# Spectral convolution and Walsh-Hadamard layer: rows in fewer, wider matmuls, the second image's modes in three parts, and x tiles issued earlier

## The chip, the cores and the metric

One Trainium2 chip, all 8 cores, two images per core (16 images in all). The metric is the device time of one launch in microseconds, that of the slowest core.

## The reference

The input x is 16 x 64 x 256 x 256, float32. Layer 0 is a Fourier layer with a local path, then a group norm; layer 1 is a Walsh-Hadamard layer with a residual:

```python
x_ft = rfft2(x)                                    # per channel
top = einsum('bixy,ioxy->boxy', x_ft[:, :, :16, :16], w1)      # complex, per mode (x, y)
bot = einsum('bixy,ioxy->boxy', x_ft[:, :, 256-16:, :16], w2)
x_spec = irfft2(out_ft)                            # out_ft is zero but for top and bot
x_loc = einsum('oi,bixy->boxy', conv_w, x) + conv_b
h = group_norm(gelu(x_spec + x_loc + x), 32 groups) * gn_w + gn_b
f = fwht(fwht(h, axis=-1), axis=-2)                # Walsh-Hadamard over w, then h
f = einsum('oc,bchw->bohw', Wq, f)                 # quaternion mixing of channels
f = sign(f) * max(abs(f) - T, 0)
y = ifwht(ifwht(f, axis=-1), axis=-2) + h
```

## The kernel before

Everything is float32 on matrices of 128 partitions. The program has two blocks, `modes` and `images`; each engine's instructions are written out in order, with semaphores between the engines.

**`modes`** (both images together). SyncE loads x in 16 groups of 8 channels, 2 MB each (`x_modes`), eight per image. VectorE folds each group (line 361), TensorE transforms along h (line 233), ScalarE copies (line 311), TensorE transposes (line 252), VectorE copies the columns (line 372). After an image's last group, `along_w` transforms along w (line 267): 33 frequencies, 2 x 2 matmuls each, in three PSUM banks (`K_BANKS`). `copy_spectrum` on ScalarE copies each bank to `raw` (line 320), `make_modes` on VectorE turns `raw` into `kept_modes` (lines 396 to 408), and ScalarE writes a negated copy (line 334). For the second image all of this follows the last x group, one after the other, for all 32 mode rows at once. Meanwhile ScalarE's queue loads the mode weights, eight chunks of 2 MB (line 314); the last three are issued at about 128 us.

Then TensorE mixes channels per mode row: q = 0 to 31, eight matmuls each (line 293), into four PSUM slots in turn; ScalarE copies each (line 346), SyncE stores four q at a time in four transfers (`store_modes`, line 194). At q = 28 ScalarE also issues the loads of the first `X_FIRST` = 3 tiles of the first image (line 340). When all stores have landed, SyncE and ScalarE load the first image's mixed modes back, transposed (`load_kept`, line 111).

**`images`**, per image. `modes_to_rows` turns kept modes into rows of the image along h: four units, each of 8 x 4 x 2 = 64 matmuls of 64 columns (line 632) in a PSUM slot of two banks; the array is used as 8 tiles of 64 x 32 (`h` picks the half of the rows, `q` the group of 32 columns). `copy_rows` copies a unit to `spec_rows`, for the first image units 0 and 2 on ScalarE (line 559) and 1 and 3 on VectorE (line 557), for the second all four on VectorE. `convolve` adds, pair by pair of tiles of x, the local path (line 647) and the inverse transform along w of `spec_rows` (line 657) in PSUM; GELU follows on ScalarE (line 755) and the statistics on VectorE (line 876). The first convolution's local part doesn't need `spec_rows`. Tiles of x are loaded by SyncE: 3 to 5 when the kept modes are there, 6 to 31 when the last row unit is in PSUM.

Then normalisation, channel mixing (lines 699, 798, 917), and 35 steps of the Walsh-Hadamard part. A step has four kinds of TensorE work, along w, along h, and both back (lines 708, 715, 724, 733), in the order written in `schedule()`. Each kind has a PSUM slot, and ScalarE, VectorE and GpSimd work between them. The `between` table places the second image's four row units in steps 0 to 2 of the first image, in slots 2 and 3: units 0 and 1 in step 0, one each in steps 1 and 2.

Each fp32 matmul leaves two records in the trace, and each has a weight load with two records of its own.

## Time and profile before

| what | us |
|---|---|
| median of 3 runs | 888.79 (888.52 to 891.98) |
| the profiled execution, its own time | 883.87 |
| its span, slowest core (core 0) | 882.1 |
| spans of the eight cores | 873.0 to 882.1 |
| TensorE busy (matmuls) | 763.5, 87% |
| VectorE busy | 588.5, 67% |
| ScalarE busy | 544.3, 62% |
| GpSimd busy | 307.1, 35% |

The span goes from the first to the last instruction on the slowest core. All times in the rows below are microseconds from the start of that span, on core 0. "Issue" as a releaser is idle time for which the profile shows no wait on another engine. The granted clock is TensorE's, as a share of its full speed.

### The profile page before, as it was taken

Reading aid. Unit: us, or ns where it says so; the run is one execution under the profiler, and the core shown is the slowest. Engines: PE = TensorE matmul, PEld = TensorE weight load, DVE = VectorE, ACT = ScalarE, POOL = GpSimd, SP = SyncE. Lnnn points to the kernel's source line nnn. Section 1 sums busy time; section 2 is a strip of 40 time slices with the busy share of each in tenths; the row PEclk is TensorE's granted clock in tenths of the full one; section 3 lists DMA queues with packets and bytes.
Section 4 is the critical chain, followed back from the end, with each engine's and each line's share of the span. In section 5 each row is a group of like instructions: output and inputs, shape, how many; then the busy total and the mean of one; then the engine's idle time right before and its main releaser. Section 6 shows DMA issues by size and latency. Waiting matters only on the chain.

```text
span 882.1 us, 19794 instructions; the slowest of 8 cores (873.0 to 882.1 us)
## 1 busy us (share of the span) xinstructions
PE 763.5 (87%) x8408; PEld 631.0 (72%) x8408; DVE 588.5 (67%) x810; ACT 544.3 (62%) x693; POOL 307.1 (35%) x196
## 2 busy tenths in 40 slices
PE   2778756449969989999999998969978999999996
PEld 0225225433359979999999984339977999999995
DVE  1676832006857757787878773985766787878784
ACT  0112213315789837878787873769946878787871
POOL 0000000000000007777777771000005777777773
PEclk9999977859979999999999999989998999999998
DMA  9999999638947811555556569917740555455554
GB/s 259 330 337 335 345 337 341 196 98 280 345 130 322 335 50 50 168 191 192 191 192 191 168 195 318 340 78 313 309 169 1 168 167 169 159 177 168 168 167 144
DMA packets 92343, 189.49 MB, mean 215 GB/s; under 512 B 10976, under 2 KB 77536, under 8 KB 87136
## 3 DMA queue, kind: packets, MB, share of 16 engines
q1 hardware_dynamic: 87632, 168.73, 56.0%
q10 hardware_dynamic: 4624, 19.50, 6.8%
q8 instruction: 67, 1.10, 0.5%
q14 instruction: 20, 0.16, 0.1%
HBM read 119.52 MB, written 68.68 MB: 213 GB/s over the span
## 4 chain that ended last, share of the span: by engine, by line
PE 77%; DMA 12%; DVE 4%; issue 3%; ACT 2%; SPq 1%; POOL 1%; ACTq 0%; DVEq 0%
PE psum L699 14%; PE psum L708 13%; PE psum L733 13%; PE psum L724 12%; DMA image<-x_modes 9%; PE psum L715 7%; PE psum L647 6%; PE psum L657 3%; PE psum L233 3%; PE psum L267 2%; PE psum L293 2%; PE psum L632 1%; DMA y<-resid 1%; DMA resid<-normed 1%; DVE image L361 1%
## 5 line engine op out<-in xcount | busy, mean ns | idle before, releaser
L842 POOL TENSOR_TENSOR soft<-soft,sign 128x1024 f32<-128x1024 f32 x64 | 146.3, 2285 | 557.2 <-ACT soft L822 554.9
L546 POOL TENSOR_TENSOR freq<-soft 128x512 f32<-128x512 f32 x128 | 160.6, 1277 | 5.0
L708 PEld LDWEIGHTS psum<-wht_full,gathered 128*128 128x128 f32 x1024 | 130.0, 199 | 11.5 <-issue 6.0
L733 PE MATMUL psum<-wht_full,along_h 128*128 128x128 f32 x1024 | 128.8, 280 | 8.7 <-DVE along_h L967 8.6
L708 PE MATMUL psum<-wht_full,gathered 128*128 128x128 f32 x1024 | 131.2, 283 | 5.7 <-ACT gathered L761 5.7
L733 PEld LDWEIGHTS psum<-wht_full,along_h 128*128 128x128 f32 x1024 | 122.7, 196 | 10.8 <-issue 10.8
L724 PE MATMUL psum<-wht_full,freq 128*128 128x128 f32 x1024 | 125.6, 276 | 0.2 <-POOL freq L546 0.2
L699 PE MATMUL psum<-mix,image 128*128 128x128 f32 x1024 | 120.0, 282 | 5.1 <-ACT image L745 5.1
L699 PEld LDWEIGHTS psum<-mix,image 128*128 128x128 f32 x1024 | 119.5, 198 | 5.4 <-issue 5.2
L932 DVE TENSOR_TENSOR soft<-psum,thr 128x1024 f32<-128x1024 f32 x64 | 78.4, 1225 | 65.8 <-ACT psum L814 65.8
L724 PEld LDWEIGHTS psum<-wht_full,freq 128*128 128x128 f32 x1024 | 120.2, 193 | 0.5 <-issue 0.5
L233 PE MATMUL psum<-image,fwd_h 128*32 128x512 f32 x320 | 56.9, 725 | 43.4 <-DVE image L361 42.9
L755 ACT ACTIVATE image<-psum,channel_cols 128x1024 f32<-128x1024 f32 (+1 forms) x66 | 68.1, 1085 | 40.9 <-PE psum L657 40.9
L960 DVE SCALAR_TENSOR_TENSOR resid<-psum,resid 128x1024 f32<-128x1024 f32 x63 | 76.7, 1217 | 18.5 <-DMA resid<-normed 15.1
L938 DVE TENSOR_TENSOR along_w<-psum,along_w 128x1024 fp32r<-128x1024 f32 x64 | 77.7, 1215 | 12.3 <-ACT along_w L818 12.3
L876 DVE BATCH_NORM_STATS2 parts<-image 128x6 f32<-128x512 f32 x128 | 77.8, 679 | 11.9 <-ACT image L755 11.8
L361 DVE TENSOR_TENSOR image<-image 128x1024 f32<-128x1024 f32 x48 | 55.9, 1220 | 44.4 <-DMA image<-x_modes 44.4
L813 ACT ACTIVATE sign<-psum 128x1024 bf16<-128x1024 f32 x64 | 65.5, 1024 | 28.8 <-PE psum L715 28.8
L822 ACT ACTIVATE soft<-soft 128x1024 f32<-128x1024 f32 x64 | 67.6, 1057 | 23.3 <-DVE soft L932 23.2
L715 PE MATMUL psum<-along_w,wht 128*128 128x512 f32 x256 | 74.9, 414 | 6.2 <-DVE along_w L938 6.2
L745 ACT ACTIVATE image<-image,st 128x1024 f32<-128x1024 f32 (+1 forms) x64 | 77.2, 1226 | 1.4 <-DVE st L908 1.4
L917 DVE TENSOR_TENSOR image<-image,psum 128x512 f32<-128x512 f32 x64 | 44.0, 687 | 42.8 <-ACT image L798 42.8
(71 smaller groups left out, 831.9 us busy)
## 6 DMA issues: line engine op xcount, KB each, us to landing
image<-x_modes SPq DMA_DIRECT2D x16, 2048.0 KB, 19.9
resid<-normed SPq DMA_DIRECT2D x126, 256.0 KB, 2.9
y<-resid SPq DMA_DIRECT2D x63, 512.0 KB, 3.2
image<-x_conv SPq DMA_DIRECT2D x54, 512.0 KB, 14.7
normed<-image SPq DMA_DIRECT2D x12, 2048.0 KB, 6.9
image<-mode_w ACTq DMA_DIRECT2D x8, 2048.0 KB, 21.9
normed<-image SPq DMA_DIRECT2D x8, 512.0 KB, 4.3
normed<-image SPq DMA_DIRECT2D x4, 1024.0 KB, 5.2
```

The lines of the kernel that those rows point to most:

```text
L233: mm = pe.matmul(psum[at:at + NPP, 2 * n + u, :], fwd_h[:, table, :], moving[:, 2 * W * j:2 * W * j + 2 * W], start=table < 2, stop=u == 0 ...
L546: engine.tensor_tensor(freq[:, i % 2, s], part[:, :, 0], part[:, :, 1], op).then_inc(freq_made, 1)
L699: mm = pe.matmul(put, image[:, at:at + P], k["mix"][:, :], start=True, stop=True)
L708: mm = pe.matmul(psum[:, bank + o, at:at + P], gathered[:, o, t, f], k["wht_full"][:, :], start=True, stop=True)
L715: mm = pe.matmul(psum[:, bank + o, :], k["wht"][:, :], along_w[:, part, 512 * o:512 * o + 512], start=(part == 0), stop=(part == 1))
L724: mm = pe.matmul(psum[:, bank + o, H * t + P * s:H * t + P * s + P], freq[:, i % 2, s, o, P * t:P * t + P], k["wht_full"][:, :], start=Tru ...
L733: mm = pe.matmul(psum[:, bank + o, W * r + P * s:W * r + P * s + P], along_h[:, s, o, P * r:P * r + P], k["wht_full"][:, :], start=True, s ...
L745: act.activation(part, part, ACT.Identity, bias=offset, scale=scale).then_inc(normed, 1)
L842: pool.tensor_tensor(part, part, sign[:, i % 2, :], ALU.mult).then_inc(soft_made, 1)
L876: op = dve.bn_stats(parts[:, 2 * i + q, :], image[:, at:at + 512])
L932: dve.tensor_tensor(put, over, k["thr"][:, :].unsqueeze(1).broadcast_to([P, 2, 2 * W]), ALU.subtract).then_inc(copied[SLOT_OF["fwd_h"]], 1)
L938: dve.tensor_tensor(along_w[:, 1, :], psum_of("fwd_w"), along_w[:, 0, :].bitcast(FP32), ALU.subtract).then_inc(copied[slot], 1)
```

## The change

Three things are changed.

1. A row unit is made by 4 x 2 x 2 x 2 = 32 matmuls of 128 columns instead of 64 of 64 columns. The columns of the constant `inv_h` are reordered so that one matmul covers two blocks of rows. The result lies differently in PSUM: the two halves of the partitions are halves of the output channels, no longer of the rows, so `copy_rows` makes four copies, each from one half of the partitions to one half, of 512 elements, in place of one copy of 128 partitions x 1024.
2. The spectrum's 33 columns are ordered so that bank 1 holds the frequencies up to 7, bank 2 those from 8 to 15 and bank 3 the sixteenth. Modes are made and negated in three parts, one for each bank, for both images. TensorE starts mixing when the first image's three parts and the second's first part are negated, and waits for the second part at q = 8 and for the third at q = 31. ScalarE negates the first image's modes ahead of copying the second's spectrum, the second's part 1 after its first bank, and parts 2 and 3 after the copies of q = 2 and q = 4.
3. ScalarE issues five tiles of x at q = 16 instead of three at q = 28. SyncE then loads tiles 5 to 7 where it loaded 3 to 5, and 8 to 31 where it loaded 6 to 31.

```diff
-X_EARLY, X_FIRST, X_SOON = 5, 3, 6
+X_EARLY, X_FIRST, X_SOON = 5, 5, 8
-ROWS_O = 8
+ROWS_O, ROWS_Q, BLOCKS = 8, 64, 2
-    K_BANKS = ((0, 16, 6), (16, 32, 7), (32, 33, 4))
+    EIGHT = MODES // 2
+    K_ORDER = [*range(EIGHT), *range(MODES + 1, MODES + EIGHT), *range(EIGHT, MODES),
+               *range(MODES + EIGHT, 2 * MODES), MODES, 2 * MODES]
+    K_BANKS = ((0, 15, 6), (15, 31, 7), (31, 33, 4))
+    FREQS = ((1, EIGHT, 1, EIGHT), (EIGHT, MODES, 15, 23), (MODES, MODES + 1, 31, 32))
+    NEGATED = ((0, EIGHT), (MODES, MODES + EIGHT - 1)), ((EIGHT, MODES), (MODES + EIGHT - 1, NX - 1)), ((NX - 1, NX),)
+    PARTS_AT = {2: 1, 4: 2}
+    PART_OF = {0: 0, EIGHT: 1, NX - 1: 2}
...
-            pe.wait_ge(modes_negated, batch)
             for q in range(NX):
+                if q in PART_OF:
+                    pe.wait_ge(modes_negated, len(FREQS) * (batch - 1) + PART_OF[q] + 1)
...
-            copy_spectrum(1, range(len(K_BANKS)))
-            for b in range(batch):
-                act.wait_ge(modes_made, b + 1)
-                act.activation(kept_modes[:, :, :, :, PRODUCTS * b], kept_modes[:, :, :, :, PRODUCTS * b + 2],
-                               ACT.Copy, scale=-1.0).then_inc(modes_negated, 1)
+            def negate(b, part):
+                act.wait_ge(modes_made, len(FREQS) * b + part + 1)
+                for q0, q1 in NEGATED[part]:
+                    op = act.activation(kept_modes[:, q0:q1, :, :, PRODUCTS * b],
+                                        kept_modes[:, q0:q1, :, :, PRODUCTS * b + 2], ACT.Copy, scale=-1.0)
+                op.then_inc(modes_negated, 1)
+            for part in range(len(FREQS)):
+                negate(0, part)
+            copy_spectrum(1, range(1))
+            negate(1, 0)
+            copy_spectrum(1, range(1, len(K_BANKS)))
             for q in range(NX):
                 act.wait_ge(mode_done, q + 1)
-                if q == NX - XS:
+                if q == NX // 2:
                     for i in range(X_FIRST):
...
+                if q in PARTS_AT:
+                    negate(1, PARTS_AT[q])
...
-            def make_modes(b):
-                dve.wait_ge(w_copied, len(K_BANKS) * (b + 1))
+            def make_modes(b, n):
+                m0, m1, cos_at, sin_at = FREQS[n]
+                dve.wait_ge(w_copied, len(K_BANKS) * b + n + 1)
...
-            put = spec_rows.rearrange("p n (h u o) -> p u h n o", h=2, o=ROWS_O)[:, i]
-            got = psum[:, 2 * slot:2 * slot + 2, :].rearrange("p h (n o) -> p h n o", o=ROWS_O)
+            put = spec_rows.rearrange("p n (h u e m) -> p u e h n m", h=2, e=2, m=ROWS_O // 2)[:, i]
+            got = psum[:, 2 * slot:2 * slot + 2, :].rearrange("p h (v n m) -> p v h n m", v=BLOCKS, m=ROWS_O // 2)
+            for v in range(BLOCKS):
+                for e in range(2):
+                    source = slice(HALF * e, HALF * e + HALF)
+                    to = slice(HALF * v, HALF * v + HALF)
+                    if engine is nc.vector:
+                        op = engine.tensor_copy(put[to, e], got[source, v])
+                    else:
+                        op = engine.activation(put[to, e], got[source, v], ACT.Copy)
+            op.then_inc(copied[slot], 1)
...
-                for o in range(ROWS_O):
-                    for q in range(BANKS):
-                        for h in range(2):
-                            half = slice(HALF * h, HALF * h + HALF)
-                            put = psum[NY * q:NY * q + NY, 2 * slot + h, :].rearrange("p (n o) -> p n o", o=ROWS_O)
-                            rows_q = k["inv_h"][half, :].rearrange("p (f u q e) -> p q u e f", f=2, q=BANKS, e=2)
-                            mm = pe.matmul(put[:, :, o],
-                                           kept[half, :, :, :, ROWS_O * i + o].rearrange("p j r a -> p (j r a)"),
-                                           rows_q[:, q], start=True, stop=True)
+                moving = k["inv_h"].rearrange("p (v g n) -> p g v n", v=BLOCKS, n=ROWS_Q)
+                for m in range(ROWS_O // 2):
+                    for e in range(2):
+                        for g in range(2):
+                            group = NY * (2 * e + g)
+                            for h in range(2):
+                                half = slice(HALF * h, HALF * h + HALF)
+                                put = psum[group:group + NY, 2 * slot + h, :].rearrange(
+                                    "p (v n m) -> p v n m", v=BLOCKS, m=ROWS_O // 2)
+                                o = ROWS_O * i + ROWS_O // 2 * e + m
+                                mm = pe.matmul(put[:, :, :, m],
+                                               kept[half, :, :, :, o].rearrange("p j r a -> p (j r a)"),
+                                               moving[half, g], start=True, stop=True)
...
+    inv_h = inv_h.reshape(P, 2, H // 16, BANKS, 2).transpose(0, 3, 2, 4, 1).reshape(P, H)
```

## Rows read from the trace of the kernel before

**Rows 1.** The page: span, rate in 40 equal slices, chain that ended last by engine.
```profile
span 882.1 us, 19794 instructions; the slowest of 8 cores (873.0 to 882.1 us)
...
GB/s 259 330 337 335 345 337 341 196 98 280 345 130 322 335 50 50 168 191 192 191 192 191 168 195 318 340 78 313 309 169 1 168 167 169 159 177 168 168 167 144
...
PE 77%; DMA 12%; DVE 4%; issue 3%; ACT 2%; SPq 1%; POOL 1%; ACTq 0%; DVEq 0%
```
**Rows 2.** The chain in order of time, 130 to 260: start, us, what.
```profile
129.99 7.42 PE psum L267 x246
137.41 1.82 issue
...
171.45 5.24 DMA mixed_modes<-raw
...
178.11 3.08 DMA kept<-mixed_modes
...
198.18 3.62 PE psum L647 x16
```
**Rows 3.** Timeline 120 to 147: start, us, instruction, count, [idle before it <- releaser].
```profile
120.35 3.50 DVE L361 TENSOR_TENSOR image<-image 128x1024 f32<-128x1024 f32 x3 [7.01 <-DMA image<-x_modes]
...
133.96 0.60 ACT L320 ACTIVATE raw<-psum 128x512 f32<-128x512 f32 x1 [5.38 <-PE psum L267]
...
140.52 0.17 DVE L396 TENSOR_SCALAR kept_modes<-raw 64x16 f32<-64x16 f32 x1 [10.58 <-ACT raw L320]
...
145.03 1.10 ACT L334 ACTIVATE kept_modes<-kept_modes 128x512 f32<-128x512 f32 x1 [3.53 <-DVE kept_modes L404]
```
**Rows 4.** Timeline 140 to 215, TensorE's matmuls in the mixing and the rows.
```profile
146.18 9.26 PE L293 MATMUL psum<-image,kept_modes 128*12 128x128 f32 x236 [6.18 <-ACT kept_modes L334]
...
157.61 5.34 PE L293 MATMUL psum<-image,kept_modes 128*12 128x128 f32 x127 [2.17 <-issue]
...
167.42 0.84 PE L293 MATMUL psum<-image,kept_modes 128*12 128x128 f32 x22 [0.47 <-issue]
...
181.32 1.82 PE L632 MATMUL psum<-inv_h,kept 64*32 64x64 f32 x104 [13.07 <-DMA kept<-mixed_modes]
...
186.31 2.14 PE L632 MATMUL psum<-inv_h,kept 64*32 64x64 f32 x128 [3.16 <-issue]
...
197.49 0.69 PE L632 MATMUL psum<-inv_h,kept 64*32 64x64 f32 x24 [1.30 <-issue]
```
**Rows 5.** DMA queues: packets, MB, share of 16 engines; TensorE's instructions.
```profile
q8 instruction: 67, 1.10, 0.5%
```
**Rows 6.** Windows: stretch, us, busy and count of each engine, clock, DMA, GB/s.
```profile
157.60:161.90 4.30, 4.29 (x96) 3.81 (x100) 0.00 (x0) 2.23 (x10) 0.00 (x0) 0.60 0.61 193
...
181.30:186.30 5.00, 1.82 (x104) 1.61 (x105) 0.00 (x0) 0.00 (x0) 0.00 (x0) 0.50 0.57 175
```
**Rows 7.** Timeline 140 to 215, issues of the x tiles and the last stores.
```profile
166.34 1.30 ACTq L340 DMA_DIRECT2D xin<-x_conv  x3
167.33 4.82 SPq L194 DMA_DIRECT2D mixed_modes<-raw  x8
```
**Rows 8.** Groups by form, 120 to 345: busy us, mean ns | idle before.
```profile
L657 PE MATMUL psum<-inv_w,spec_rows 32*64 32x256 f32 x512 | 18.3, 394 | 0.0
```
**Rows 9.** Timeline 308 to 350, steps 0 to 2 of the first image.
```profile
321.77 2.62 PE L632 MATMUL psum<-inv_h,kept 64*32 64x64 f32 x178
...
338.44 1.22 DVE L557 COPY spec_rows<-psum 128x1024 f32<-128x1024 f32 x1
...
340.34 0.69 DVE L966 TENSOR_TENSOR along_h<-first_t,psum 128x512 f32<-128x512 f32 x1 [0.69 <-ACT first_t L831]
...
342.21 1.95 PE L733 MATMUL psum<-wht_full,along_h 128*128 128x128 f32 x16
```
**Rows 10.** Windows in and after those steps; busy PE, PEld, DVE, ACT, POOL.
```profile
322.90:341.70 18.80, 16.54 (x521) 15.18 (x512) 12.84 (x14) 11.24 (x15) 8.27 (x5) 1.00 0.01 3
345.00:510.00 165.00, 165.00 (x1365) 160.44 (x1364) 134.19 (x159) 132.46 (x158) 126.59 (x79) 1.00 0.56 182
```

More of the change, by code:

```diff
@@ L267, in along_w @@
                                 mm = pe.matmul(psum[C * half:C * half + C, bank, NY * (k - k0):NY * (k - k0) + NY],
-                                               cols_of[b][:, s, SLOTS_OF_K[k], :], fwd_w[:, s, :], start=(s == 0), stop=(s == 1))
+                                               cols_of[b][:, s, SLOTS_OF_K[K_ORDER[k]], :], fwd_w[:, s, :], start=(s == 0), stop=(s == 1))
                     mm.then_inc(w_done, 1)
@@ L395, in make_modes @@
                         put = kept_modes[part_rows, :, :, :, PRODUCTS * b + 1 + product]
-                        dve.tensor_scalar(put[:, 0], cos[:, 0], -1.0 if minus else 1.0, None, ALU.mult)
-                        for negative in range(2):
-                            last = MODES + 1 if negative else MODES
-                            q0 = MODES if negative else 1
-                            to = put[:, q0:q0 + last - 1]
-                            c, s = cos[:, 1:last], sin[:, MODES + 1:MODES + last]
+                        if n == 0:
+                            dve.tensor_scalar(put[:, 0], cos[:, 0], -1.0 if minus else 1.0, None, ALU.mult)
+                        c, s = cos[:, cos_at:cos_at + m1 - m0], sin[:, sin_at:sin_at + m1 - m0]
+                        for negative in range(0 if m0 < MODES else 1, 2):
+                            q0 = m0 + MODES - 1 if negative else m0
+                            to = put[:, q0:q0 + m1 - m0]
                             if not minus:
@@ L416, in _ @@
                 if g == MODES_AT:
-                    make_modes(0)
+                    for n in range(len(FREQS)):
+                        make_modes(0, n)
                 if g == CONSTANTS_AT:
                     make_constants()
-            make_modes(batch - 1)
+            for n in range(len(FREQS)):
+                make_modes(batch - 1, n)
 def images(nc, psum, x, mixed_dram, normed_dram, y_out, k, batch):
@@ L552, in copy_rows @@
         def copy_rows(engine, i, slot):
-            put = spec_rows.rearrange("p n (h u o) -> p u h n o", h=2, o=ROWS_O)[:, i]
-            got = psum[:, 2 * slot:2 * slot + 2, :].rearrange("p h (n o) -> p h n o", o=ROWS_O)
-            if engine is nc.vector:
-                engine.tensor_copy(put, got).then_inc(copied[slot], 1)
-            else:
-                engine.activation(put, got, ACT.Copy).then_inc(copied[slot], 1)
+            put = spec_rows.rearrange("p n (h u e m) -> p u e h n m", h=2, e=2, m=ROWS_O // 2)[:, i]
[9 more added lines that the diff above has]
+            op.then_inc(copied[slot], 1)
         @block.sync
```

## The prediction, made before the changed kernel was run

> **What bounds the kernel now.** I read the page first, then the chain that ended last, then the timeline around the places of the change. The span is 882.1 us and the chain lies on TensorE for 77% of it, on DMA for 12% [rows 1]. The long middle (steps of the transform) is a full TensorE: 165.0 us busy in a stretch of 165 [rows 10]. The edits don't touch that. They touch two stretches: the end of the mode stage with the first image's rows, about 130 to 198 us, and steps 0 to 2 of the first image, 318 to 342 us, where the second image's rows are made.
>
> In the first stretch the chain reads [rows 2]: the transform along w until 139.8, a pause with no matmul until 146.18, the mixing, stores of the mixed modes that land at 176.7, loads of them that land at 181.2, the rows, and the first convolution at 198.18. The pause is a chain of small steps [rows 3]: ScalarE copies the last two pieces of spectrum, VectorE makes the second image's modes from 140.52, ScalarE negates them at 145.03, and only then does TensorE mix.
>
> The second thing to see is how TensorE's work is cut up [rows 4]. In the rows it runs 104 records, then 128, 128, 128 and 24, each lot of 128 in 2.14 us, with idle time "issue" in the four places between them, 3.16 us in the first and 1.30 in the last, 7.9 in all; no operand is waited for. The same cut after 128 records shows in the mixing. TensorE's instruction queue moved 67 packets with 1.10 MB, 16.4 KB each [rows 5], and 2 x 8408 matmul and load records over 67 is 251. I take it that a lot is one delivery of instructions, and that deliveries, not matmuls, set the pace here: 5.0 us from the first start to the next (181.32 to 186.31), 11.2 us for the next three (186.31 to 197.49; 4.27, then about 3.45 each), and 5.66 in the mixing while weights still arrive (157.61 to 163.27).
>
> The Trainium skill would have it otherwise (Runtime: NRT & Kernel Launch, Instruction fetch mechanics): instructions come in 16 KiB blocks of 256, fetched while the block before runs, and hidden because dispatch is slower than the fetch. The trace agrees with the block and not with the hiding. By that rule the gaps would belong to something else, and the shorter instruction stream would not remove them; that is priced as the second rival.
>
> **Edit 1: modes in three parts.** The spectrum columns are reordered so that the first bank holds all that mixing q = 0 to 7 and 16 to 22 needs. That bank is copied at 133.96 for 0.60 us today [rows 3] (120 records instead of 128 from 129.99, so no later). VectorE then needs 12 instructions; the row of 16 elements took 0.17 us, and the whole set today (12 instructions, 140.52 to 145.0) 4.5 us, so a set with half the elements costs 2.3 to 3.1 us: ready at 137.7 at the latest. ScalarE's two negations have 240 of the 512 columns that took 1.10: about 0.6 us, 138.3. TensorE is itself busy with the transform until 140.0, so the mixing starts at 140.0 instead of 146.18: 6.2 us earlier, with 1.7 us to spare. The first image's negation (1.1 us) moves into ScalarE's idle time before 133.96 (5.4 us). Parts 2 and 3 of the modes (some 3 us of VectorE, from 139.9) are ready at about 143; they are wanted at q = 8, after 140.0 + 3.7 us at the earliest. Behind ScalarE's waits for them stand only the copies of the mixing, which have four PSUM slots of room. The first image's modes, cut the same way, cost VectorE some 2 us more near 100 us, where it still waits for x later, for 7.01 us up to 120.35 [rows 3]; so nothing.
>
> **What the mixing makes of it.** Not 6.2 us. The pause had let the next instructions arrive: 236 records ran in one go [rows 4]. Now the mixing uses 110 records of the lot begun at 139.23, then 128, 128, 128 and 18, so four deliveries lie between 139.2 and its end, most of them under weight traffic. At 5.66 us each the last lot starts at 161.9 and TensorE ends at 162.8. If each pause drops the clock (0.60 granted in 157.6 to 161.9, after the pause of 2.17 us, a mix of the levels 1.2 and 2.4 GHz [rows 6]) a delivery costs up to 6.8 us and it ends at 167. Today it ends at 167.42 + 0.84 = 168.3. I take 164.6, nearer to the measured spacing: 3.7 us gained, bounds 1.3 and 5.5.
>
> **Edit 2: five x tiles at q = 16.** Today three are issued by ScalarE at 166.34 for 1.30 us, just ahead of the last stores, whose last one needs 5.24 us to land [rows 2, 7]; their 1.5 MB fill that time. Now 2.5 MB stand behind the weights in ScalarE's queue from about 153 us. In the slice from 154 to 176 us, 196 GB/s or 4.3 MB were moved [rows 1]; less 1.5 MB of x and some 1.5 of stores, 1.3 MB of weights were left at 154, so they end near 158, and at the 340 GB/s of the slices before the tiles are through near 166. ScalarE loses 5 x 0.43 = 2.2 us at q = 16 in place of 1.3 at q = 28; TensorE can run four modes on meanwhile, and pauses for instructions anyway. The last stores then meet a nearly empty queue. The nearest row for a small transfer alone is the load of the kept modes, 3.08 us; 5.24 less that is 2.2, and ScalarE's 1.3 us before the last copies is gone too. I take 2.2 us, bounds 0 (the tiles slow the stores in the middle, SyncE's issues of 4.82 us for 8 grow, nothing is left) and 3.5. SyncE still loads three tiles when the rows start, 5 to 7 instead of 3 to 5; the rest follow the last row, and the convolutions pair by pair want them no sooner than now. Nothing.
>
> So the rows start 5.9 us earlier, at 175.4.
>
> **Edit 3: rows in half as many matmuls, first image.** 256 records of 128 columns instead of 512 of 64. The nearest row for their cost is line 657, which also keeps eight tiles of the array busy: 18.3 us for 512 records of 256 columns, 36 ns each, so 18 ns for 128 columns at the high level and 36 ns at half of it. The granted clock in the rows is 0.50 throughout 181.3 to 186.3 [rows 6, 8]. TensorE's own work is then 256 x 36 ns = 9.2 us at most, about what it is today (four lots of 2.15 = 8.6), and the gain is in deliveries: 104 records (3.7 us), the second lot at +5.0, its 128 records to +9.6, 24 more to +10.5, or +11.4 if the last delivery is late. With today's 17 ns a record it is 5.0 + 4.27 + 0.4 = 9.7. Today it takes 198.18 - 181.32 = 16.9. I take 11.1: 5.8 us gained, bounds 4.9 and 7.2.
>
> The copies get four pieces of 512 elements in place of one of 1024. The nearest rows are 0.60 us (ScalarE, line 320) and 0.69 us (VectorE, line 966), both from PSUM [rows 3, 9], so up to 2.4 and 2.8 us in place of one of about 1.06 and of 1.22 [rows 9]. Only the last one, VectorE's, follows the rows. The first convolution's x part covers it: 3.62 us of matmuls that don't need it [rows 2]. If the clock were high there, it would be half of that, and 1.0 us would stick out. Nothing, bound +1.0.
>
> **Edit 3, second image.** Here TensorE gains: 128 records took 2.0 to 2.6 us [rows 9] with one pause more. But all four copies are VectorE's. Today one is 1.22 us; four of them at 2.5 to 2.8 add 5.2 to 6.2 us. In the 18.8 us from 322.9 VectorE is busy 12.84 us, so 6.0 us are free [rows 10]. Step by step, the pieces of units 0 and 1 end at about 329.6, where the next subtraction, which also needs the absolute values, could start at 327.5 and today starts at 330; those of unit 3 at 340.7 instead of 339.66, and line 733, at 342.21 today, could start at 342.1. I take 0, bounds -0.3 and +1.2. Later, with the rows gone, VectorE has 165 - 134 us free [rows 10] and the lag dies out.
>
> **Sum.** -3.7 - 2.2 - 5.8 + 0 = -11.7 us. Against the profiled execution's own 883.87 us (span 882.1, 1.8 around it) that is 872.2, a ratio of 0.9868. The median of the runs is 888.79, 4.9 above it; the same ratio gives 877.1, and I predict 877.
>
> **Rivals.**
> 1. As summed, 0.74. Own range: all small bounds -6.2 -> 882.6 and all large -16.5 -> 872.3 are unlikely together; 873.5 to 881.
> 2. A part of it doesn't come, 0.15. The gaps are not set by the count of instructions: the rows then take 7.9 us of gaps and 9.2 us of matmuls, 17.1, no gain, and the sum is -5.9: 882.9. Or the deliveries eat the whole earlier start of the mixing: -8.0, 880.8. For it: the pauses stretch with traffic. Against it: the pauses come after 128 records, wherever they fall in a unit.
> 3. More, 0.05: the clock stays high through mixing and rows, deliveries at 3.5 us: -17, 872.
> 4. Slower, 0.04. The pieces of the copies. If a piece on half of the partitions with runs of four elements costs as much as the whole copy (1.22 us), VectorE needs 14.6 us more in steps 0 to 2 against 6.0 free, +8.6, and 1.3 us stick out in the first image. It decides against the 11.7 when a piece costs more than about 1.3 us, on top of which ScalarE's would have to rise too. Against it: 512 elements take 0.69 us in every row.
> 5. No change, 0.02: the x tiles in the middle hold the last weights and stores up by their whole 7.7 us and the mixing gains nothing; still -2 to -4.
>
> I put faster by over 0.5% (4.4 us, about what a measurement of this kernel can tell from none) at 0.91, within it 0.05, slower 0.04. The range 872 to 883 takes in rivals 1 to 3 but for their ends.
>
> **What would show it.** After: the mixing's first record within 0.5 us of the transform's last; pauses after 110, 128, 128 records; its end at 163 to 167; the last store landing under 3.5 us; 256 records of rows in two pauses, 10 to 11.5 us; pieces of about 0.6 us; line 733 first at 342.2 less the earlier gain; VectorE's last fold still at 120.35. The prediction is wrong if the rows still show four pauses, if pieces cost over 1 us, or if the kept modes land less than 4 us earlier.

## The result, and the profile after

The changed kernel took 904.11 us (median of 4 runs), the kernel before 889.44 (4 runs): ratio 1.0128, 95% interval 1.0094 to 1.0161. I had forecast 877 us, ratio 0.9868. The ratio is taken from the fast executions alone; it leaves out one of 993.07 us, in which the four cores of one die had a mean clock of 0.79 to 0.81. A ratio within 2% of 1 isn't taken for a difference here, but the forecast lies far outside this interval: the prediction is wrong in sign and size. The experiments below show two separate things: the gain of 11.7 us isn't there, and the 1.3% of this first comparison isn't shown to be the change's either. The step of the prediction that failed most is the second image's rows, put at 0 us and measured at 3.6 to 3.8 us with 1.7 us behind it.

The page of the changed kernel, from its slowest core:

```profile
span 901.3 us, 18827 instructions; the slowest of 8 cores (875.9 to 901.3 us)
...
PE 781.4 (87%) x7896; PEld 639.5 (71%) x7896; DVE 602.2 (67%) x852; ACT 550.0 (61%) x707; POOL 306.6 (34%) x196
...
PEclk9989887657877898999999999997998999999999
...
PE 72%; DMA 15%; DVE 6%; ACT 4%; issue 2%; SPq 0%; ACTq 0%; DVEq 0%
```

512 matmul records are gone, as they should be, and still TensorE is busy for longer. The clock row says why: 8s and 7s from slice 9 on. Six of the cores, and two windows (clock is the third number from the end; behind the window and its length stand TensorE's busy time and records):

```profile
core 0: 883.0 us, clock 0.940
core 1: 888.7 us, clock 0.937
core 2: 886.5 us, clock 0.938
core 3: 875.9 us, clock 0.945
core 4: 888.4 us, clock 0.921
core 5: 901.3 us, clock 0.916
```
```profile
215.00:260.00 45.00, 45.00 (x608) 15.59 (x608) 32.84 (x53) 26.89 (x26) 0.00 (x0) 0.80 0.61 188
...
215.00:244.00 29.00, 29.00 (x482) 10.81 (x474) 25.75 (x43) 21.12 (x20) 0.00 (x0) 1.00 0.80 240
```

The first window is core 5, the second core 0, both in the first image's convolutions. TensorE is busy throughout in both. Core 5 has a granted clock of 0.80 there, between its two levels of 1.2 and 2.4 GHz (0.50 and 1.00), and core 4 beside it 0.81, both from about 190 to 312 us with short breaks. A pair of tiles takes 3.52 us instead of 2.93, the channel mixing 66 and 68 us instead of 60. That is some 15 to 20 us, and it decides the slowest core. The cores of the kernel before had 0.94 to 1.00 from 215 to 248 us in its profiled execution, and none of them a stretch near 0.81. So before anything else it has to be known whether the change brings this on.

The mode stage on core 0, timeline 140 to 182, the answer to [rows 3, 4, 7] (line 274 is the transform along w, 301 the mixing, 357 the issue of x tiles, 201 the stores):

```profile
140.95 1.28 PE L274 MATMUL psum<-fwd_w,cols 128*64 128x32 f32 x18 [0.25 <-issue]
...
142.16 4.97 PE L301 MATMUL psum<-image,kept_modes 128*12 128x128 f32 x109
...
148.54 3.68 PE L301 MATMUL psum<-image,kept_modes 128*12 128x128 f32 x127 [1.42 <-issue]
...
151.62 16.45 SPq L201 DMA_DIRECT2D mixed_modes<-cols  x16
155.82 4.25 PE L301 MATMUL psum<-image,kept_modes 128*12 128x128 f32 x84 [3.60 <-issue]
...
158.05 3.91 ACTq L357 DMA_DIRECT2D xin<-x_conv  x5
...
162.59 5.35 PE L301 MATMUL psum<-image,kept_modes 128*12 128x128 f32 x128 [2.53 <-ACT cols L363]
...
168.13 1.94 PE L301 MATMUL psum<-image,kept_modes 128*12 128x128 f32 x64 [0.19 <-DMA image<-mode_w]
168.47 3.82 SPq L201 DMA_DIRECT2D mixed_modes<-raw  x8
```

The mixing does start with the end of the last transform (142.2), and then takes 28 us instead of 22: two pauses of the kind "issue", which I read as waits for instructions, one for ScalarE, which needs 3.91 us for five issues, and at q = 28 the last chunk of weights, which has only just landed. Cores 5 and 6 wait 3.92 and 2.29 us for it.

The rows, same core (the fourth line is VectorE's copy of the last unit), and what TensorE waited for on core 1 from 193 to 250, with totals, counts and the longest:

```profile
187.88 3.68 PE L663 MATMUL psum<-inv_h,kept 64*32 64x128 f32 x128 [2.02 <-issue]
...
192.98 1.09 PE L663 MATMUL psum<-inv_h,kept 64*32 64x128 f32 x24 [1.42 <-issue]
...
194.00 3.38 PE L678 MATMUL psum<-xin,conv 64*64 64x512 f32 x16
...
194.14 2.79 DVE L583 COPY spec_rows<-psum 64x512 f32<-64x512 f32 x4 [2.30 <-PE psum L663]
...
203.81 0.65 PE L678 MATMUL psum<-xin,conv 64*64 64x512 f32 x2 [1.45 <-issue]
```
```profile
PE psum L678 <- issue: 3.5, 1, 3.5
PE psum L663 <- issue: 1.6, 1, 1.6
PE psum L688 <- DVE spec_rows L583: 1.1, 1, 1.1
```

Two pauses in the rows, not four. From the first record of the rows to the first convolution it is 11.4 us on this core and 9.7 us as the median of the eight. But a pause of 0.8 to 3.8 us now stands in the first pairs of convolutions on every core, where the kernel before had 0.8 us at most, and on four cores the last copy sticks out by 1.1 us.

Steps 0 to 3 on core 0, the answer to [rows 9]:

```profile
318.55 2.70 PE L663 MATMUL psum<-inv_h,kept 64*32 64x128 f32 x128
...
321.19 5.61 DVE L583 COPY spec_rows<-psum 64x512 f32<-64x512 f32 x8
...
329.34 1.43 PE L746 MATMUL psum<-along_w,wht 128*128 128x512 f32 x4 [4.03 <-DVE along_w L969]
...
330.56 3.34 PE L739 MATMUL psum<-wht_full,gathered 128*128 128x128 f32 x16
...
335.99 2.14 POOL L873 TENSOR_TENSOR soft<-soft,sign 128x1024 f32<-128x1024 f32 x1 [1.87 <-ACT soft L853]
336.15 2.27 DVE L881 COPY gathered<-image 128x512 f32<-128x512 f32 x1
...
338.33 2.79 DVE L583 COPY spec_rows<-psum 64x512 f32<-64x512 f32 x4
...
342.58 2.72 PE L764 MATMUL psum<-wht_full,along_h 128*128 128x128 f32 x16 [2.81 <-DVE along_h L998]
345.10 2.92 PE L755 MATMUL psum<-wht_full,freq 128*128 128x128 f32 x16
```

The gather in the same place of the kernel before, and the granted clock of the changed kernel (third number from the end) after the wait of 4.03 us:

```profile
338.10 0.42 DVE L850 COPY gathered<-image 128x512 f32<-128x512 f32 x1
```
```profile
330.50:333.90 3.40, 3.40 (x25) 3.21 (x28) 2.83 (x4) 1.94 (x2) 3.32 (x3) 0.56 0.00 0
```

From the second image's first rows to the first inverse transform along w it is 24.0 us, where it was 20.4. TensorE stands 4.03 us while VectorE copies, and its next 16 records take 3.34 us instead of 1.95 at a granted clock of 0.56. VectorE's gather takes 2.27 us instead of 0.42: it starts 0.16 us after GpSimd's product and ends 0.3 us after it. The two kinds of work from 342.58 take 2.72 and 2.92 us instead of 1.95 each, behind another wait of 2.81 us; on this core these are the 1.7 us by which the time from there to the second image's convolution is longer in the table below. The Trainium skill (SBUF — State Buffer, Who interferes with whom) has VectorE's copies in their fast mode and GpSimd exclude each other, whoever starts second waiting for the whole instruction; this pair of rows agrees.

Counted from the second image's first rows, the path can be followed. Line 746 after the wait starts at +10.8, where line 715 of the kernel before started at +10.9, so the wait of 4.03 us by itself loses nothing. Then the slower 16 records make VectorE's line 969 1.2 us late, the gather adds 1.85 and the four pieces of copy 1.57. Less 0.7 us in which VectorE stood before, its next addition is 4.0 us late, and the inverse transform that waits for it 3.6.

### The profile page after: what moved, and what is told of

The parts are those of the page before. It is cut to its first block, busy times and chain, and to the rows that moved or that the text cites. A ratio compares the mean times of both kernels' runs of the same rounds, so it can differ in the third digit from the quotient of the medians.

```text
span 901.3 us, 18827 instructions; the slowest of 8 cores (875.9 to 901.3 us)
## 1 busy us (share of the span) xinstructions
PE 781.4 (87%) x7896; PEld 639.5 (71%) x7896; DVE 602.2 (67%) x852; ACT 550.0 (61%) x707; POOL 306.6 (34%) x196
## 4 chain that ended last, share of the span: by engine, by line
PE 72%; DMA 15%; DVE 6%; ACT 4%; issue 2%; SPq 0%; ACTq 0%; DVEq 0%
PE psum L739 13%; PE psum L764 12%; PE psum L755 12%; PE psum L730 11%; PE psum L678 7%; PE psum L746 7%; DMA image<-x_modes 6%; DMA image<-mode_w 5%; PE psum L688 4%; PE psum L240 3%; ACT image L776 1%; DVE image L380 1%; DMA y<-resid 1%; PE psum L274 1%; DMA normed<-image 1%
## 5 line engine op out<-in xcount | busy, mean ns | idle before, releaser
L739 PEld LDWEIGHTS psum<-wht_full,gathered 128*128 128x128 f32 x1024 | 128.9, 198 | 11.7 <-issue 6.0
L730 PE MATMUL psum<-mix,image 128*128 128x128 f32 x1024 | 126.6, 291 | 6.1 <-ACT image L776 5.1
L730 PEld LDWEIGHTS psum<-mix,image 128*128 128x128 f32 x1024 | 125.8, 207 | 6.7 <-issue 5.2
L764 PEld LDWEIGHTS psum<-wht_full,along_h 128*128 128x128 f32 x1024 | 120.8, 194 | 12.4 <-issue 12.4
```

The source lines that it names most:

```text
L730: mm = pe.matmul(put, image[:, at:at + P], k["mix"][:, :], start=True, stop=True)
L739: mm = pe.matmul(psum[:, bank + o, at:at + P], gathered[:, o, t, f], k["wht_full"][:, :], start=True, stop=True)
L764: mm = pe.matmul(psum[:, bank + o, W * r + P * s:W * r + P * s + P], along_h[:, s, o, P * r:P * r + P], k["wht_full"][:, :], start=True, s ...
```

## The experiments

Each core's mean clock is on record for all executions but three of the kernel before in the first comparison, and pairs of cores (0 and 1, 2 and 3, ...) with a mean under 0.93 appeared in all kernels. Times of whole runs are therefore read with a second measure, the mean span of the cores whose clock was 0.93 or more ("clear cores"). It isn't the metric, and it was chosen after the first runs. Its standard error (s.e.) takes the cores as independent. With a limit of 0.92, parts_first would have 874.3, rows_shared 874.2 and all_shared 873.2; the others move by 1.5 us at most. Stages are medians over the eight cores of one profiled execution, from the start of a matmul to the start of a matmul. Most kernels were profiled with some cores at the low clock, which lengthens the convolutions and the later stages.

| kernel | chip | runs | median, us (before beside it) | clear cores: n, mean span +- s.e. | low pairs |
|---|---|---|---|---|---|
| before | A | 7 | 908.5 | 32: 878.6 +- 0.9 | 11 of 28 |
| before | B | 16 | 933.9 | 28: 879.2 +- 0.9 | 50 of 64 |
| before | C | 17 | 933.3 | 20: 878.7 +- 1.4 | 57 of 68 |
| before | D | 11 | 935.8 | 10: 879.7 +- 1.6 | 39 of 44 |
| changed | first | 4 | 904.1 (889.4) | 22: 883.2 +- 1.1 | 5 of 16 |
| changed (after_again) | B | 8 | 927.9 (933.9) | 14: 879.1 +- 2.0 | 25 of 32 |
| rows_only | A | 6 | 914.3 (908.5) | 25: 879.0 +- 1.1 | 11 of 24 |
| modes_only | A | 6 | 905.4 (908.5) | 24: 877.4 +- 1.0 | 12 of 24 |
| x_only | A | 5 | 926.0 (908.5) | 11: 880.0 +- 1.4 | 14 of 20 |
| second_old | A | 4 | 912.5 (908.5) | 14: 873.5 +- 1.8 | 9 of 16 |
| rows_first | B | 4 | 926.4 (933.9) | 10: 873.8 +- 2.2 | 11 of 16 |
| copies_only | B | 9 | 933.4 (933.9) | 6: 879.2 +- 2.6 | 33 of 36 |
| parts_first | B | 11 | 928.9 (933.9) | 26: 872.2 +- 1.1 | 31 of 44 |
| x_late | C | 10 | 930.6 (933.3) | 20: 880.5 +- 1.2 | 30 of 40 |
| parts_first_late | C | 8 | 920.3 (933.3) | 24: 872.3 +- 1.2 | 20 of 32 |
| rows_shared | D | 4 | 922.9 (935.8) | 12: 872.0 +- 1.5 | 10 of 16 |
| all_shared | D | 8 | 922.3 (935.8) | 10: 870.0 +- 2.3 | 27 of 32 |

| stage, us | before | changed | modes_only | x_only | rows_only |
|---|---|---|---|---|---|
| last transform along w to first mixing | 6.3 | 0.2 | 0.2 | 6.3 | 6.2 |
| first to last mixing | 20.1 | 27.8 | 25.0 | 24.7 | 20.5 |
| last mixing to first rows | 12.5 | 9.7 | 12.5 | 9.2 | 12.2 |
| rows, first image | 16.0 | 9.6 | 15.7 | 16.7 | 9.5 |
| last rows to last inverse along w | 49.2 | 55.2 | 49.5 | 49.8 | 51.0 |
| second image's rows to first inverse along w | 20.4 | 24.0 | 20.7 | 20.5 | 24.2 |
| from there to the second image's convolution | 187.4 | 189.1 | 187.4 | 187.4 | 189.1 |

The changed kernel's 55.2 contains the low clock of cores 4 and 5; in the same kernel's second profile it is 51.1. Only three of the executions on chips A to D had no low pair, all on chip A: 890.5 us of the kernel before, 886.3 of rows_only and 884.6 of modes_only.

**The changed kernel again, beside the one before (after_again).** No edit.

> The changed kernel once more, side by side with the kernel before on one chip. Pairs of cores with a mean clock under 0.93 were seen in runs of every kernel, the one before too. Theory A (these pairs come by chance and are not the change's): about as many pairs in the runs of either kernel, and the cores outside such pairs (clock 0.928 and more) longer than before's by 2 to 6 us. Rival B (the change brings them on): clearly more pairs in the changed kernel's runs than in the runs of before beside them.

Ratio 0.9861, interval 0.9815 to 0.9906: on this chip the same kernel is 1.4% below the one before, again less than 2%. The low clock came in 50 of 64 pairs of the kernel before and in 25 of 32 of the changed one. Its two comparisons have opposite signs, each with an interval that leaves out 1, so such an interval here covers the scatter of the runs and not which runs happen to meet the low clock. That is theory A: nothing here makes the pairs the change's. On clear cores both kernels are equal, 879.1 and 879.2; the 2 to 6 us I expected there didn't show on this chip (on the first chip the changed kernel had 883.2, and beside it only one execution of before has its cores on record: 877.7 as the mean of its eight).

**Edit 3 alone (rows_only).** The matmuls, the copies and the constant's order as in the change, the rest as before.

> Edit 3 alone: rows of both images in half as many matmuls, with the split copies; modes and x tiles as before. Theory A (the second image's split copies on VectorE cost about 5 us in steps 0 to 3, the first image's rows gain about 6, and the low clock of a pair of cores comes from elsewhere): rows of the first image 10 to 11.5 us instead of 16.5, start of rows to start of line iw (first inverse transform along w) 24 us instead of 20.4, time 0 to -2 us against the kernel before, no core under 0.93 mean clock. Rival B (the wider matmuls bring on the low clock in the convolutions): a pair of cores at a granted clock near 0.8 from about 200 us on, time +10 us or more.

Rows 16.0 -> 9.5 us; steps 20.4 -> 24.2 and 187.4 -> 189.1; convolutions 49.2 -> 51.0. Clear cores 879.0 against 878.6. -6.5 + 1.8 + 3.8 + 1.7 = +0.8: all that the rows gain comes back. The gain was nearer 0 than the -2 I expected at best. Low pairs came in 11 of 24 against 11 of 28 for the kernel before, so rival B isn't borne out.

**Edit 1 alone (modes_only).**

> Edit 1 alone: modes in three parts, x tiles and rows as before. Theory A (TensorE starts mixing about 6 us earlier but then waits for instruction deliveries and for the last weight chunk): mixing ends within 2 us of where it ends before, time within 3 us of before. Rival B (the early start without a pause for TensorE brings on the low clock of a pair of cores): +10 us or more, with a mean clock under 0.93 on a pair.

Mixing begins 6.1 us earlier and lasts 4.9 us longer; 1.2 us are left, and 877.4 +- 1.0 against 878.6 +- 0.9 on clear cores is no measurable difference. As theory A had it.

**Edit 2 alone (x_only).**

```diff
-X_EARLY, X_FIRST, X_SOON = 5, 3, 6
+X_EARLY, X_FIRST, X_SOON = 5, 5, 8
-                if q == NX - XS:
+                if q == NX // 2:
```

> Edit 2 alone: five x tiles at q = 16, modes and rows as before. Theory A (2.5 MB more in the same queue slow the mode stores and ScalarE, and the last stores land in about the same time): mixing ends 1 to 4 us later, rows start 0 to 3 us later, time +0 to +3 us. Rival (as predicted): the last stores land in about 3 us instead of 5.2 and the rows start 2 us earlier.

The rival's part is true by itself: last mixing to first rows 12.5 -> 9.2. But the mixing is 4.6 us longer; together +1.3 us. Core 0, timeline 155 to 176:

```profile
159.60 3.08 ACTq L340 DMA_DIRECT2D xin<-x_conv  x5
...
163.31 4.96 PE L293 MATMUL psum<-image,kept_modes 128*12 128x128 f32 x170 [1.80 <-ACT cols L346]
...
167.91 5.98 SPq L194 DMA_DIRECT2D mixed_modes<-raw  x8
170.66 1.21 PE L293 MATMUL psum<-image,kept_modes 128*12 128x128 f32 x22 [2.39 <-issue]
```

**x tiles after the last store (x_late).** The kernel before, ScalarE's three issues moved behind its loads of the kept modes.

```diff
-                if q == NX - XS:
-                    for i in range(X_FIRST):
-                        act.dma_start(t["xin"][:, i]...
             load_kept(act, t, mixed_dram, 0, (1,))
+            for i in range(X_FIRST):
+                act.dma_start(t["xin"][:, i]...
```

> The kernel before with the first three x tiles issued by ScalarE after the loads of the kept modes instead of at q = 28. Theory A (x tiles beside the mode stores hold them up): last mixing matmul to first rows matmul 10 to 11 us instead of 12.7 to 13.5; rows begin 2 us earlier, convolution not held up. Rival: the stores take as long by themselves, no change.

Last mixing to first rows 11.4 us, against 12.5 in the kernel before and 12.8 and 13.2 in the two kernels below with the old place of the issues on this chip. The rows themselves take 19.0 instead of 16.0. I read this as the tiles travelling beside the instructions that the rows wait for; it wasn't tried by itself. Clear cores 880.5: no gain. The part of theory A on the stores holds, less than I gave, and the saving doesn't.

**Half of the matmuls (half_count)** and **wide matmuls twice (twice)**, what paces the rows; both are read from their traces. The first is the kernel before with only every second channel of the first image's rows computed, so the other channels are left out of its result:

```diff
-                for o in range(ROWS_O):
+                for o in range(0, ROWS_O, 2 if m == 0 else 1):
```

> The kernel before with every second matmul of the first image's rows left out (half of its rows' channels are not computed; 32 matmuls of 64 columns a unit). Theory A (instruction deliveries pace the rows): 8 to 10 us for 256 records, with pauses after 104 and 232 records, about what the rows in wide matmuls take (9 to 10 us). Rival (the matmuls' own time paces them): 256 x 17 ns = 4.3 us without pauses.

The second has the wide form for the first image, each matmul issued two times.

> Wide matmuls for the first image's rows only, each of them issued twice (same values written again): 64 matmuls of 128 columns a unit, as many instructions as before. Theory A: 512 records in 15.5 to 17.5 us, with four pauses as before, or with shorter ones since the records themselves take 29 ns at half the clock instead of 17. Rival (the number of columns alone paces): twice the 9.3 us of the wide rows, 18.6 us.

Rows of 9.0 us (256 records) and 17.0 us (512 records of 128 columns). Core 0 of either:

```profile
177.54 1.82 PE L632 MATMUL psum<-inv_h,kept 64*32 64x64 f32 x104 [10.99 <-DMA kept<-mixed_modes]
...
181.70 2.14 PE L632 MATMUL psum<-inv_h,kept 64*32 64x64 f32 x128 [2.34 <-issue]
...
186.52 0.67 PE L632 MATMUL psum<-inv_h,kept 64*32 64x64 f32 x24 [2.69 <-issue]
```
```profile
178.95 3.83 PE L658 MATMUL psum<-inv_h,kept 64*32 64x128 f32 x104 [11.70 <-DMA kept<-mixed_modes]
183.65 4.06 PE L658 MATMUL psum<-inv_h,kept 64*32 64x128 f32 x128 [0.88 <-issue]
187.93 2.82 PE L658 MATMUL psum<-inv_h,kept 64*32 64x128 f32 x128 [0.22 <-issue]
191.38 2.83 PE L658 MATMUL psum<-inv_h,kept 64*32 64x128 f32 x128 [0.64 <-issue]
195.39 0.73 PE L658 MATMUL psum<-inv_h,kept 64*32 64x128 f32 x24 [1.17 <-issue]
```

Half of the instructions with the columns halved too take as long as the wide form (9.0 and 9.5); as many instructions with twice the columns take about as long as before (17.0 and 16.0), the pauses shrinking as the records grow. Here the count of instructions sets the time, not the columns nor the matmuls' own time (4.5 us of matmuls in half_count's rows, 14.2 in twice's). Both rivals are out.

**Second image's rows as before: with the change (second_old), with edit 3 alone (rows_first), with edits 1 and 3 (parts_first).**

```diff
+                if m == 1:
+                    (64 matmuls of 64 columns a unit; their columns lie side by side in the reordered constant)
...
+            if b == 1:
+                (one copy of 128 partitions x 1024, as before)
```

> The changed kernel with the second image's rows made as before (64 matmuls of 64 columns a unit, one copy). Theory A: 5 us less than the changed kernel (steps 0 to 3 as before), the low clock of a pair of cores stays, so about +9 us against the kernel before in the slowest core. Rival: the second image's split copies are what matters in all, and the time falls to the one before or under it.

> Edit 3 for the first image alone, all else as before. Theory A: rows 16.5 -> 9.5 us, of which 1 to 4 us come back as a wait for instructions or for VectorE's last copy in the first convolutions; steps 0 to 3 as before; -3 to -6 us on cores outside low-clock pairs. Rival (all comes back in the convolutions, which x tiles bound): 0.

> Edit 1 and edit 3 for the first image alone; second image's rows and the x tiles as before. Theory A (x tiles at q = 16 and the split copies on VectorE give back what the rest gains): cores outside low-clock pairs 4 to 8 us shorter than before's; rows of the first image about 9.5 us, steps 0 to 3 as before (20.4 us from the second image's rows to line 764's first matmul). Rival (the shorter rows only move the wait into the convolutions): 0 to -2 us.

Steps 20.4 us and 187.4 again in second_old. Clear cores 873.5, 873.8 and 872.2; the slowest core of second_old was still at 912.5 against 908.5, with low pairs in 9 of 16. rows_first is 5.2 us below rows_only, on another chip but with nearly equal kernels before (879.2 and 878.6). That is 3.8 + 1.7 within the scatter: the second image's rows are what eats the first image's gain. Between rows_first and parts_first the modes in parts are worth 1.6 us, less than their scatter. The convolutions keep their 1.3 us more (50.5) in rows_first. In whole runs, rows_first has a ratio of 0.988 (0.970 to 1.006), no proof by itself.

**The copies alone (copies_only).** The kernel before with each unit's copy in four pieces of 64 partitions x 512, all within their partitions.

> The kernel before with only the copies of the rows cut into four pieces of 64 partitions x 512 elements. Theory A (the pieces on VectorE are what the second image pays for): a unit's copy 2.8 us on VectorE and 2.4 us on ScalarE, 2 to 4 us more between the second image's rows and the first inverse transform along w, up to 1.2 us more at the first convolution, time +3 to +6 us on cores outside low-clock pairs. Rival (the wider matmuls or the shifted partitions cost it): no change.

A miss: clear cores 879.2 against 879.2, though there are only six of them. VectorE pays (core 5, timeline 333 to 362):

```profile
337.13 5.21 DVE L560 COPY spec_rows<-psum 64x512 f32<-64x512 f32 x8
...
345.25 1.15 PE L719 MATMUL psum<-along_w,wht 128*128 128x512 f32 x4 [0.83 <-DVE along_w L942]
345.35 2.59 DVE L560 COPY spec_rows<-psum 64x512 f32<-64x512 f32 x4
...
355.06 2.02 PE L737 MATMUL psum<-wht_full,along_h 128*128 128x128 f32 x16
```

2.59 us a unit, and the steps lose 0.3 us against rows_first (22.0 and 21.7; all cores of rows_first and six of copies_only had the clock near 0.81 there), within the bounds of the prediction's working. With the old matmuls TensorE waits 0.83 us at the place where the changed kernel waits 4.03, and its clock stays up. Pieces that cross the halves of the partitions take 2.79 instead of 2.59.

**Two pieces each for ScalarE and VectorE (rows_shared), and with it the modes in parts and the late x tiles (all_shared).** all_shared has the modes in three parts as in modes_only and the x tiles as in x_late, neither of which was a measurable gain by itself.

```diff
+    act: copy_part(act, i, slot, 0).then_inc(rows_half, 1)        # after gather_first
-    dve: copy_rows(dve, i, slot)
+    dve: copy_part(dve, i, slot, 1).then_inc(copied[slot], 1)     # its second piece waits for rows_half
```

> Edit 3 alone (as rows_only), but of the second image's four pieces of copy per unit ScalarE makes two and VectorE two. Theory A (VectorE's pieces leave TensorE idle, its clock falls, and the late VectorE then meets GpSimd): start of the second image's rows to the first inverse transform along w 20 to 21 us (in cores at full clock) instead of 24, and 187.4 us after it instead of 189.1; cores with a clock of 0.93 or more at 873 to 875 us. Rival (the wide matmuls in the steps cost it): 23.5 us and more, 879 us.

> Modes in three parts, wide rows for both images, the second image's copies shared by ScalarE and VectorE, and the first three x tiles issued after the loads of the kept modes. Theory A: cores with a clock of 0.93 or more at 870 to 873 us, against 879 before and 872.3 with the second image's rows as before (parts_first_late). Rival (the gains don't add): 875 us and more.

Core 2 of rows_shared, timeline 310 to 331, the same steps:

```profile
313.00 2.42 ACT L565 ACTIVATE spec_rows<-psum 64x512 f32<-64x512 f32 x4
...
314.04 2.84 DVE L563 COPY spec_rows<-psum 64x512 f32<-64x512 f32 x4
...
319.93 1.17 PE L740 MATMUL psum<-along_w,wht 128*128 128x512 f32 x4 [1.99 <-DVE along_w L968]
...
320.93 1.95 PE L733 MATMUL psum<-wht_full,gathered 128*128 128x128 f32 x16
```

The wait is 1.99 us and the next records run at full clock. From the second image's rows to the first inverse transform along w it is 18.8 us (median; 18.2 and 18.3 on the two clear cores) against 24.2 with VectorE alone and 20.4 before: the wide matmuls save 1.6 us here once VectorE isn't in the way. So it takes both: the wide matmuls with shared copies cost nothing, the four pieces on VectorE with the old matmuls (copies_only) cost 0.3 us, and the two together cost 3.8. The pieces of copies_only don't cross the halves of the partitions, which is worth 0.2 us a unit. Clear cores 872.0, 7.0 us less than rows_only and 7.7 less than before on the same chip. all_shared has 870.0 +- 2.3 against 879.7 +- 1.6 beside it. In the metric its ratio is 0.989 (0.978 to 0.9995), which is unclear: none of these kernels is shown to be faster by 2% in its slowest core. all_shared is the lowest of the kernels by clear cores, though not separated from parts_first and parts_first_late (872.2, 872.3).

**Edits 1 and 3 with the late x tiles, second image as before (parts_first_late).**

> Modes in three parts, wide rows for the first image only, first three x tiles issued after the loads of the kept modes. Theory A: the gains add: rows of the first image start 2 to 4 us earlier than with the x tiles at q = 28 and end near 186 us where before has 196.4; 6 to 10 us less than before on cores outside low-clock pairs. Rival: the x tiles now come late for the first convolutions and give it back there.

From the last transform to the rows 34.0 us (0.2 + 23.6 + 10.2) against 38.9 before, rows 10.9. 872.3, 6.4 us below before on the same chip: the lower end of what theory A gave. The first image's rows end near 188.7, not near 186. Against parts_first the earlier start of the rows is paid back inside them (10.9 for 9.0), as in x_late.

## Why the prediction was wrong

**The instruction count sets the rows' time: right.** To the first convolution I forecast 11.1 us instead of 16.9, a gain of 5.8; measured as medians it is 9.7 and 10.4 (two profiles) instead of 16.2, with two pauses and 29 ns a record at half clock against the 36 I allowed. half_count and twice show the mechanism. It had a tail that I priced at nothing: a pause of 0.8 to 3.8 us then stands in the convolutions, where the x tiles are being loaded, and VectorE's last copy sticks out by 1.1 us on some cores, the bound I had named. Together +1.3 to +1.9 us. That the pause is a delivery still owed is my reading of "issue", not tried.

**Second image, 0 us: the step that failed most.** Measured +3.6 to +3.8 and 1.7 behind it. The sum for VectorE was right: copies_only, which has the same pieces and the old matmuls, costs 0.3. What failed is that I followed VectorE and not TensorE. The wide rows of units 0 and 1 end 2.6 us sooner after their start, TensorE then stands for 4.03 us, and two things of this trace were not in my working: records after such a wait take 3.34 us instead of 1.95, and VectorE, late against GpSimd, loses 1.85 us in the gather. So the term that I put at 0, bounds -0.3 and +1.2, was +3.6 to +3.8 and another 1.7. second_old takes it all away with the old rows, rows_shared with two pieces on ScalarE. The parts of it (1.2 by the clock, 1.85 by the gather, 1.57 by the longer copy, less 0.7 of VectorE's idle time and less what TensorE had waited anyway) are read from core 0's trace, not tried one by one. Rival 4 had named the copies, but at 1.22 us a piece; the pieces took 0.70.

**Mixing starts at once, and gains 3.7 us: half right.** The start is 0.2 us behind the transform, as said. The mixing's end isn't earlier by more than 1.2 us (modes_only), just under the lower bound of 1.3, and the deliveries ate the rest, as rival 2 had it. I took 5.66 us a delivery from the row at 157.6; from one lot to the next under weight traffic it took 7.6 and 7.3 us here (140.95, with the transform's last 18 records and the mixing's first 109, then 148.54 and 155.82), more than the 6.8 of my bound.

**Five x tiles at q = 16, -2.2 us: wrong sign.** The last stores did gain, 3.3 us, more than I took. I had ScalarE at 0.43 us an issue from [rows 7]; in the middle of the weight traffic it is 0.5 to 0.8, five hold it for 2.6 to 3.9 us, TensorE runs out of its four slots (1.0 to 2.8 us), SyncE's 16 issues take 16.45 us, and on two cores of the changed kernel the mixing waits over 2 us for the last weights. +1.3 us in x_only. I had written that TensorE "pauses for instructions anyway"; the pauses came one after the other.

**The sum.** Forecast -11.7. Measured in clear cores on one chip: 0. By stage from after_again: from the last transform to the rows 38.9 -> 37.2 (-1.7), rows 16.0 -> 10.2 (-5.8), convolutions +1.9; with the steps' +3.6 and +1.7 of the first profile, as those of after_again hold the low clock, it is -0.3. I had named rows starting less than 4 us earlier as a sign of being wrong. They started 1.7 us earlier after the transform's end, and at 182.8 and 179.9 us of the span instead of 180.4. My range also left out the two bounds of +1.0 and +1.2 for the copies, with which all small bounds together are -4.0 us.

**The recorded +1.3%: not foreseen by any rival.** It is the slowest core's clock. That the changed kernel's four runs had a low pair each time, and before's four by their times (888.5 to 892.0) none, stays unexplained; with 50 of 64 against 25 of 32 elsewhere, the change isn't shown to matter for it. What brings the low clock on is open. On the first chip the clear cores of the changed kernel are also 4 us longer than on chip B; the transform along w ended there at 143.3 against 140.2 us before, but on chip B too it ended at 142.8, and kernels with the old mode stage had 142.0 to 143.3 on chips B to D. Why is open.

## What to carry to other kernels

Count instructions as well as columns in stretches of tiny matmuls: here pauses came after every 128 records, and half the count took 9.0 to 9.5 us instead of 16.0, with a pause more in the next stage. Before making one engine's part shorter, ask how long it will then stand: here the work after the wait ran at a clock of 0.56, and what it made late then ran into another engine's instruction. Cut copies into pieces only if another engine has room for some of them. And where whole cores change clock by chance, compare the cores that did not, beside the metric, and let no comparison of four runs decide 1%.

## What the runs showed of the hardware that I had not expected

- Pairs of neighbouring cores (0 and 1, 4 and 5, ...) have stretches of about 110 to 170 us, with short breaks, at a granted clock near 0.81. They stand in 14 of the 16 traces, those of the kernel before and modes_only being free of them, and start near 190, 260 or 600 us; each costs some 15 to 25 us. On chip B 50 of 64 pairs of the kernel before had a mean clock under 0.93, on chip A 11 of 28.
- Consecutive VectorE pieces of 64 partitions x 512 from PSUM took 2.59 us for four within their partitions and 2.79 with the halves crossed, against 1.22 for the whole unit.
- VectorE's SBUF copy of 0.42 us took 2.27 us when it started 0.16 us after a GpSimd product of 2.14 us.
- ScalarE's three issues of x tiles near the end of the mixing took 0.41 to 0.44 us each on six cores of the kernel before and 0.7 and 0.9 us on the other two; its five issues in the middle of the weight traffic took 0.54 to 0.78 us each in the changed kernel.
